# Graph attention: the one-hot columns of the edges made by ScalarE (absolute value and rectifier, four tiles at a time) in place of a comparison on VectorE (eight tiles at a time)

**Profiler page.** How to read it: one execution, slowest core, us unless ns; L and a number is a source line. 1 busy time by engine, 2 the same in 40 slices (tenths; PEclk the granted TensorE clock), 3 DMA queues, 4 the chain that set the end, 5 groups by cost and what they waited for, 6 DMA issues and landing times. The chain is left out here.

```text
span 3177.9 us, 60089 instructions
## 1 busy us (share of the span) xinstructions
PE 2140.8 (67%) x13048; PEld 1784.0 (56%) x13049; DVE 2054.2 (65%) x5492; ACT 1130.5 (36%) x3527; POOL 1920.8 (60%) x2110
## 2 busy tenths in 40 slices
PE   4556999975676677667767675666666666667650
PEld 3434899964565565556656543555555555555540
DVE  5555222235777777777777675677777777777666
ACT  1000344422344343344444431343344444443343
POOL 3600111127777777777777335777777777777727
PEclk6665899985667767776776686667777777786765
DMA  7889211124444444444444514444444444444432
GB/s 214 225 250 271 83 36 39 37 78 130 129 122 130 128 128 121 128 130 128 128 123 123 54 52 121 130 131 123 126 129 130 127 121 126 130 130 124 109 33 74
DMA packets 276093, 385.16 MB, mean 121 GB/s; under 512 B 121804, under 2 KB 207772, under 8 KB 275676
## 3 DMA queue, kind: packets, MB, share of 16 engines
q0 software_dynamic: 80768, 220.05, 25.1%
q1 hardware_dynamic: 145628, 163.04, 16.5%
q10 hardware_dynamic: 49536, 0.55, 0.9%
HBM read 360.42 MB, written 23.02 MB: 121 GB/s over the span
## 5 line engine op out<-in xcount | busy, mean ns | idle before, releaser
L1326 POOL DMA_INDIRECT wide<-kv,a_source x1664 | 1679.1, 1009 | 536.3 <-issue 470.3
L1357 PE MATMUL psum<-wide 128*128 128x136 f32 x3328 | 743.0, 380 | 316.7 <-DVE acc L1555 312.0
L1346 PE MATMUL psum<-wide,a_hot_t 128*128 x3328 | 692.1, 372 | 245.8 <-DVE wide L1474 140.4
L1357 PEld LDWEIGHTS psum<-wide 128*128 128x128 f32 x3328 | 627.7, 269 | 409.5 <-DVE acc L1555 321.1
L1346 PEld LDWEIGHTS psum<-wide,a_hot_t 128*128 128x128 f32 x3328 | 595.8, 266 | 314.9 <-issue 308.0
L1555 DVE TENSOR_TENSOR acc<-acc,psum 128x136 f32 x1664 | 488.9, 294 | 303.9 <-issue 124.5
L1413 ACT ACTIVATE a_edge_q<-psum 128x16 f32<-128x16 f32 x416 | 76.6, 184 | 1356.8 <-PE psum L1357 451.8
L1421 ACT ACTIVATE wide<-iota_n,a_spot 128x128 f32<-128x128 f32 x1664 | 526.7, 391 | 29.9 <-PE psum L1357 16.6
L1474 DVE TENSOR_TENSOR wide<-psum,wide 128x512 f32<-128x512 f32 x416 | 286.2, 688 | 290.0 <-DMA wide<-kv,a_source 277.8
L1425 ACT ACTIVATE wide<-wide,ones 128x512 f32<-128x512 f32 x416 | 300.3, 722 | 13.5
L1477 DVE TENSOR_REDUCE a_score<-wide 128x16 f32<-128x512 f32 x416 | 286.4, 688 | 14.3
(11 more groups left out here) (254 smaller groups left out, 2054.6 us busy)
## 6 DMA issues: line engine op xcount, KB each, us to landing
acc<-in_edge_attr SPq DMA_DIRECT2D x344, 192.0 KB, 3.4
a_place<-places SPq DMA_DIRECT2D x104, 512.0 KB, 4.1
wide<-kv,a_source POOLq DMA_INDIRECT x1664, 2.8
kv<-acc SPq DMA_DIRECT2D x49, 128.0 KB, 1.7
kv<-p_pairs SPq DMA_DIRECT2D x49, 128.0 KB
c_node<-drec ACTq DMA_DIRECT2D x344, 1.5 KB
a_cut<-breaks SPq DMA_DIRECT2D x208, 8.1 KB
acc<-in_x SPq DMA_DIRECT2D x49, 64.0 KB, 1.8
```

The lines of the kernel that those rows point to most:

```text
L1326: pool.indirect_dma_start(out=ring[:, at.b, n, :], out_offset=None, in_=kv[:, :], in_offset=bass.IndirectOffsetOnAxis(ap=source[at.b][:, n ...
L1346: last = pe.matmul(query_out(q)[:, t, :], hot_t[:, q * QUAD + t, :], queries_of(m, held[q % 2 * QUAD + t]), start=True, stop=True, skip_gr ...
L1357: last = pe.matmul(sum_out(q, t), hot[q % 2][:, t, :], ring[:, (at.b + back) % 2, q * QUAD + t, LEAD:KV], start=True, stop=True, skip_grou ...
```

**Starting point.**

| what | value |
|---|---|
| median of three runs | 3176.68 us |
| the profiled execution | 3179.64 us |
| its span | 3177.9 us |
| busy: PE, DVE, POOL, ACT | 2140.8, 2054.2, 1920.8, 1130.5 us |
| granted clock of TensorE, mean share of full | 0.73 |

**Task.**

```python
q = (x @ Wq + bq).reshape(n, H, C)      # H = 4 heads, C = 32
k = (x @ Wk + bk).reshape(n, H, C)
v = (x @ Wv + bv).reshape(n, H, C)
e = (ea @ We).reshape(-1, H, C)
kj = k[src] + e
alpha = jnp.einsum('ehc,ehc->eh', q[dst], kj) / jnp.sqrt(jnp.float32(C))
amax = jax.ops.segment_max(alpha, dst, num_segments=n)
ex = jnp.exp(alpha - amax[dst])
denom = jax.ops.segment_sum(ex, dst, num_segments=n)
w = ex / (denom[dst] + 1e-16)
msg = (v[src] + e) * w[:, :, None]
out = jax.ops.segment_sum(msg, dst, num_segments=n).reshape(n, D)
```

**Change tried.**

`make_hot` of VectorE is gone. ScalarE gets `make_columns`: two instructions of four tiles each (128x512), the absolute value of lane minus place, and the rectifier of one minus it, in place. It stands at the end of every slot, after `make_rows`, and for the first turn of a layer eight times ahead of the rest. The semaphore `made_hot` now counts quads (8 a turn) and no longer parts (4 a turn), and TensorE waits for it in every quad.

```diff
@@ sync
-                    at.wait(made_hot, PARTS, PARTS + PARTS // 2)
+                    at.wait(made_hot, QUADS, QUADS + QUADS // 2)
                     load_places(g + 2, 0)
...
@@ tensor
-                if q % 2 == 0:
-                    at.wait(made_hot, PARTS, q // 2 + 1 + PARTS * later)
+                at.wait(made_hot, QUADS, q + 1 + QUADS * later)
...
@@ scalar
+            def make_columns(at, later, q):
+                h, here = q * QUAD // HALF, q * QUAD % HALF
+                at.wait(place_in[h], 16, 16 + 16 * later)
+                columns_of = hot_t[:, q * QUAD:(q + 1) * QUAD, :].rearrange("p t e -> p (t e)")
+                act.activation(columns_of, place[h][:, here * P:(here + QUAD) * P], ACT.Abs, bias=lane[:, 0:1], scale=-1.0
+                               ).then_inc(apart_t, 1)
+                at.wait(apart_t, QUADS, q + 1 + QUADS * later)
+                act.activation(columns_of, columns_of, ACT.Relu, bias=ones[:, 0:1], scale=-1.0).then_inc(made_hot, 1)
...
                     if at.has(back):
                         make_rows(at, back, q)
-
+                    if at.has(-1):
+                        if s == 0:
+                            at.wait(begin_there, 1, 1)
+                        make_columns(at, 1, s)
+
+            for q in range(QUADS):
+                make_columns(Turn(act, 0), 0, q)
             turns_of(act, step)
@@ vector
-            def make_hot(at, later, part):
-                h, here = part * PART // HALF, part * PART % HALF
-                at.wait(place_in[h], 16, 16 + 16 * later)
-                dve.tensor_scalar(hot_t[:, part * PART:(part + 1) * PART, :].rearrange("p t e -> p (t e)"),
-                                  place[h][:, here * P:(here + PART) * P], lane[:, 0:1], None, ALU.is_equal
-                                  ).then_inc(made_hot, 1)
...
-                    if s % 2 == 1 and at.has(-1):
-                        if s == 1:
-                            at.wait(begin_there, 1, 1)
-                        make_hot(at, 1, s // 2)
...
-            for part in range(PARTS):
-                make_hot(Turn(dve, 0), 0, part)
```

More of the change, by code:

```diff
@@ L1234, in attend_stage @@
         (cleared, made_hot, products, multiplied, reduced, edge_there, apart, hot_there, weighted, added, linked,
-         columns, decayed, grown, begun, begin_there) = (sem(n) for n in (
+         columns, decayed, grown, begun, begin_there, apart_t) = (sem(n) for n in (
             "cleared", "made_hot", "products", "multiplied", "reduced", "edge_there", "apart", "hot_there", "weighted",
-            "added", "linked", "columns", "decayed", "grown", "begun", "begin_there"))
-        PARTS = QUADS // 2
-        PART = G // PARTS
+            "added", "linked", "columns", "decayed", "grown", "begun", "begin_there", "apart_t"))
         block = inner.enter_context(nc.Block())
@@ L1301, in step @@
                 if at.has(-2):
-                    at.wait(made_hot, PARTS, 2 * PARTS)
+                    at.wait(made_hot, QUADS, 2 * QUADS)
                     load_places(g + 2, 1)
@@ L1310, in _ @@
             for h in (0, 1):
-                sp.wait_ge(made_hot, (h + 1) * PARTS // 2)
+                sp.wait_ge(made_hot, (h + 1) * QUADS // 2)
                 load_places(1, h)
```

**After the run.** New time over old: 0.986, so faster.

The changed kernel takes 3129.91 us (median of four runs, 3124.62 to 3136.09). The kernel before, run beside it, takes 3175.88 us (3169.33 to 3176.99). The ratio is 0.986, with a 95% interval of 0.9837 to 0.9883, so the change saves 46 us, between 37 and 52. I had forecast 3121 us and a saving of 56 us. The profiled execution of the changed kernel took 3131.36 us. The span of its profile, from the first instruction to the last, is 3129.6 us, against 3177.9 us before.

What follows compares the result with a forecast made beforehand. POOL's gathers were taken to bound both layers. Comparison collisions (-52 us) and the other collisions (-4) made -56, from 3179.64 to 3124 us, then 3121 because the profiled execution was 3 us above the median; range 3100 to 3152.

Steps and rivals of the forecast that it cites:

- POOL sets the pace, and the comparison lengthens its gathers: Attention loops: both layers run at POOL's pace, and 198 gathers overlapping a VectorE comparison are 54.6 us too long in sum.
- POOL never waits: Gaps between gathers: 0.305 us each on average, also where a semaphore is named, so POOL waits for no other engine.
- The comparison's 52 us: Gathers beside VectorE's comparison: removing it saves 52 us, with part of each layer's first long gather left to the clearing.
- The other collisions, -4 us: Gathers beside VectorE's weighing of the values: 4 us fewer delays, taken between bounds of +36 and -20.
- in step: Rival, chance 0.20: VectorE starts scores on each landing, weighings collide only in slots 1 and 2; -20 us more, 3105 us.
- the other collisions grow: Rival, chance 0.12: weighings move into the gathers' sensitive moment, up to their random share; +36 us, 3161 us in all.
- ACT's work and waits, 0 us: ScalarE in the loops: 11.6 us more work a turn and the added semaphore waits stay hidden, cost 0.
- The start of a layer: Eight column pairs on ScalarE take 11.6 us and delay the first scores by 4 us, without POOL waiting; cost 0.
- ACT's program makes POOL wait: Rival, chance 0.07: ScalarE's longer loop pauses at the turning point and POOL waits; 69 us slower, 3246 us.
- No effect on POOL: Rival, chance 0.06: the gathers are long for another reason, the comparison only happens to be near; about 3177 us.
- Everything outside the loops, 0 us: Stages outside the gather loops: the drain stays at 54 us, and no change was counted for projection and output stage.

**Why the prediction was right, and where it was off.**

- **POOL sets the pace, and the comparison lengthens its gathers**: right. The comparison kept and slowed (4.0 us of collisions), added back (52.2 us), halved (24.7 us) and removed (0) all say so. The stretches fell by 60.1 us by the first traces and by 49.9 by the second, against the 56 of the sum. That POOL never waits was not quite true: eight gaps of the kernel before were longer than 0.305 us, by 3.1 us in sum. I had judged the gaps by their mean under "issue", and this hid them.
- **The comparison's 52 us**: right in size, with one step wrong. All 54.6 us of collisions are gone (51.1 by the second trace). The prediction left some 2.3 us of them to the clearing, which was to hold the first long gather of each layer until about 698.4. It does not: beside the clearing alone gathers take 0.96 to 1.10 us, and the longest of the changed kernel is 1.487 us. The 3.19 and 3.387 us came with the comparisons behind the clearing. Their delay began before the first of them is recorded as started (698.29, when the gather of 696.56 should have ended at 697.5); why is open.
- **The other collisions, -4 us**: 41.2 became 36.3 us by the first traces, 34.8 became 38.7 by the second. The sign is open; that it is small is shown. The 4 us were a guess between bounds 56 us apart, and that they came out near is luck. The rivals *in step* (-20) and *the other collisions grow* (+36) are both refuted. How far they can move is seen with the comparison added back, where they fell to 23.6 us.
- **ACT's work and waits, 0 us**: right, even at double the load. The start of a layer was easier than worked out: ACT's first column instruction began at 695.11 and not at 698.29, and the first scores came at 706.42, 13.6 us after the first gather, against 12.2 before and not 4 us later. The rival *ACT's program makes POOL wait* is refuted: no gap on POOL is over 0.32 us. *No effect on POOL* falls with the mean gather of 0.975 us.
- **Everything outside the loops, 0 us**: this is the term that was wrong. The prediction gave the drain "as it was", which held, and said nothing of the projection and the output stage, on which none of the changed lines bears. They cost 4.4 and 8.3 us, by the number of instructions ahead of them. The working took "same instructions" for "same time". The span's own terms, -1.1 for the start, -60.1 for the gathers and 13 for these stages, take 3179.64 to 3131.4 us, and the profiled execution took 3131.36. The total missed the forecast by 9 us and not by 13, because in these traces the gathers gained 4 us more than the sum.
- **The reference**: I worked from one trace of the kernel before whose gathers took 1679.1 us, against 1669.5 us in its second. Such a difference between two executions is a sixth of the 57.4 us that the gathers gained. The medians on the second chip give a gain of 38.5 us, and both measured gains lie below the forecast of 56.

VectorE's pauses at the loop's turning point also changed (the earlier trace rows has one of 7.11 us). Before, the first layer has ten of 3.6 to 4.0 us ahead of the additions and the second ten of 5.7 to 7.6; in the changed kernel one layer has ten of 4.1 to 4.5 us, and the other none over 2.5 us. Each of the eight long gaps of the kernel before stands 8 to 15 us behind a pause of 6.7 to 7.6 us, and the second trace has the same picture; kernels without such pauses have no gap over 0.36 us. That a late VectorE reached POOL there through TensorE's `products` is likely. It is not shown: no experiment was made for it, and the profile names no releaser.

**What to carry to other kernels.**

Look for the engine whose gaps are all equal, and ask what makes its own instructions long; work moved off an engine with time to spare can be worth its collisions alone, and work put on another with time to spare can cost nothing. Before crediting or blaming such a change with a per cent, compare the stages that it doesn't touch: here the place of the code took back more than a quarter of the measured gain (13 of 46 us). Slowing an instruction where it stands is an experiment that tells a lock from load: here the comparison collided at its doubled rate only. That isn't a rule for all of VectorE's work, since the weighing with its two inputs collides as well, and the clearing, at 5.61 us far longer than both, does not.

**What the runs showed of the hardware.**

- A comparison of 1024 columns at 0.749 us holds an indirect DMA's issue back by 0.49 us; the same work at 1.445 us hardly does (inside the loops 3 gathers, 0.3 us in sum, where the faster one has 46 to 50 us).
- A clearing of 5.61 us holds no gather back by itself (1.10, 0.98 and 0.96 us beside it), but with comparisons behind it the third gather took 3.19 us.
- A multiplication with both inputs in the core's memory (128x512, 0.68 us) delays the issue too, by as much as 0.53 us (1.487 over 0.955); halving it took most of the long gathers away (36.9 to 8.3 us).
- 40 increments of a semaphore ahead of it on VectorE took the output stage from 99.6 to 91.2 us, with the same operations in it; 39 to 96 more instructions on ACT took the projection from 100.9 to about 97.
- Writing 1023 columns as 3 by 341 and reading them as 11 by 93 changed nothing in the comparison's rate (0.745 us); a gap of one column after each tile of the target did (1.139 us for 896).
